# From the third tile on, two tiles mixed together on eight squares of the array

### Which function is being tuned?

```python
out = jnp.einsum('boi,bih->boh', agg_w, x) + agg_b[:, :, None]      # the mix, and y

qg, sg = _dynamic_quant(x_flat, inv_gate)                            # x_flat: y in bfloat16
qu, su = _dynamic_quant(x_flat, inv_up)
gate_out = _quant_gemm(qg, sg, w_gate, s_wgate)                      # 512 -> 256
up_out = _quant_gemm(qu, su, w_up, s_wup)
inter = jax.nn.silu(gate_out) * up_out                               # clipped to +-10, bfloat16
qi, si = _dynamic_quant(inter, inv_inter)
out = _quant_gemm(qi, si, w_down, s_wdown)                           # 256 -> 512
x = x + out
```

### What was edited?

Tiles 0 and 1 are mixed as before. From tile 2 on, an even tile c and the odd tile c + 1 are mixed together in the even step, by eight products. Tile c uses the diagonal squares; the rows of tile c + 1 lie turned by 32 partitions in a second buffer, so that quarter m of its output comes from the next group of 32 rows of the array, and goes to the other PSUM bank. Odd tiles from 3 on are therefore loaded turned, in two transfers (96 and 32 partitions), and a second time unturned at the end of the queue for the last sum. The mixing matrices of odd tiles are placed by separate copies. The eviction of y is as it was. The diff (declarations are left out):

```diff
@@ place_blocks @@
-        def place_blocks(copy, share, samples):
+        def place_blocks(copy, share, quarters):
             first, end = BLOCK_SHARES[share]
-            for s in samples:
-                src = agg_ps[s * C:(s + 1) * C, OG - 1 - s:OG - 1 - s + C]
-                last = copy(blocks_all[s * C:(s + 1) * C, first:end, :],
-                            src.rearrange("p o (t s) -> p t o s", s=G)[:, first:end, :, s])
+            for m in quarters:
+                weights = agg_ps[m * C:(m + 1) * C, OG - 1 - m:OG - 1 - m + C].rearrange("p o (t s) -> p t o s", s=G)
+                if end <= PAIRED:
+                    last = copy(blocks_all[m * C:(m + 1) * C, first:end, :], weights[:, first:end, :, m])
+                else:
+                    for odd in range(2):
+                        last = copy(blocks_all[m * C:(m + 1) * C, first + odd:end:2, :], weights[:, first + odd:end:2, :, (m - odd) % G])
             return last
 
         def slid_quarters(n):
@@ -268,6 +275,14 @@
         @block.sync
         def _(sp):
             def load_x(t):
+                if t >= PAIRED and t % 2:
+                    n = (t - PAIRED) // 2
+                    sp.dma_start(x_turned[C:, n, :], x_tiles[t][:P - C]).then_inc(x_turned_in[n], 16)
+                    sp.dma_start(x_turned[:C, n, :], x_tiles[t][P - C:]).then_inc(x_turned_in[n], 16)
+                else:
+                    sp.dma_start(x_sb[:, t, :], x_tiles[t]).then_inc(x_in[t], 16)
+
+            def load_x_again(t):
                 sp.dma_start(x_sb[:, t, :], x_tiles[t]).then_inc(x_in[t], 16)
 
             def load_wgu(n):
@@ -290,6 +305,9 @@
             sp.dma_start(row_sb[:, 3 * H:], rows[:, 3 * H:]).then_inc(glu_rows_in, 16)
             for t in range(4, T):
                 load_x(t)
+
+            for t in range(PAIRED + 1, T, 2):
+                load_x_again(t)
 
             for c in range(T - 1):
                 wait_tile(sp, res_done, c)
@@ -535,11 +553,14 @@
                 if has(s, "res") and s - LAG["res"] < T - 1:
                     c = s - LAG["res"]
                     wait_tile(dve, down_done, c)
+                    if c >= PAIRED and c % 2:
+                        dve.wait_ge(x_in[c], 16)
                     if c >= RES_BUFS:
                         dve.wait_ge(out_stored[c % RES_BUFS], 16 * (c // RES_BUFS))
                     nc.vector.scalar_tensor_tensor(out=res[:, c % RES_BUFS, :], in0=down_bank(c), scalar=inter_scale(scales, c),
                                                    in1=x_sb[:, c, :], op0=ALU.mult, op1=ALU.add).then_inc(res_done, 1)
             b = (T - 1) % RES_BUFS
+            dve.wait_ge(x_in[T - 1], 16)
             dve.wait_ge(out_stored[b], 16 * ((T - 1) // RES_BUFS))
             for n, half in enumerate(LAST_HALVES):
                 dve.wait_ge(last_down_done, n + 1)
@@ -587,19 +608,37 @@
                 last = nc.tensor.matmul(bias_ps[b * C:(b + 1) * C, :], top_half(mix[:, C * C:]), samples, start=True, stop=True)
             last.then_inc(bias_mm, 1)
 
-            def mix_tile(c):
+            def wait_blocks(c):
                 for n, (at, _) in enumerate(BLOCK_SHARES):
                     if c == at:
                         pe.wait_ge(blocks_dve, n + 1)
                         pe.wait_ge(blocks_act, n + 1)
+
+            def quarter(m):
+                return slice(m * C, (m + 1) * C)
+
+            def mix_tile(c):
+                wait_blocks(c)
                 pe.wait_ge(x_in[c], 16)
                 wait_tile(pe, y_done, c - 2)
-
-                for b in range(G):
-                    quarter = slice(b * C, (b + 1) * C)
-                    last = nc.tensor.matmul(mix_ps[c % 2][quarter, :], blocks_all[quarter, c, :], x_sb[quarter, c, :],
+                for m in range(G):
+                    last = nc.tensor.matmul(mix_ps[c % 2][quarter(m), :], blocks_all[quarter(m), c, :], x_sb[quarter(m), c, :],
                                             start=True, stop=True)
                 last.then_inc(mix_done, 1)
+
+            def mix_pair(c):
+                wait_blocks(c)
+                n = (c - PAIRED) // 2
+                pe.wait_ge(x_in[c], 16)
+                pe.wait_ge(x_turned_in[n], 2 * 16)
+                wait_tile(pe, y_done, c - 1)
+                for m in range(G):
+                    nc.tensor.matmul(mix_ps[0][quarter(m), :], blocks_all[quarter(m), c, :], x_sb[quarter(m), c, :],
+                                     start=True, stop=True)
+                    turned_m = quarter((m + 1) % G)
+                    last = nc.tensor.matmul(mix_ps[1][quarter(m), :], blocks_all[turned_m, c + 1, :], x_turned[turned_m, n, :],
+                                            start=True, stop=True)
+                last.then_inc(mix_done, 2)
 
             def turn_tile(c):
                 wait_tile(pe, qT_done, c - 2)
@@ -626,8 +665,8 @@
                         for i in range(IC):
                             last = nc.tensor.transpose(tri_ps[:, i * P:(i + 1) * P], rounded[:, i * P:(i + 1) * P], eye16)
                         last.then_inc(tri_done, 1)
-                    if has(s, "mix") and s > AHEAD:
-                        mix_tile(s)
+                    if has(s, "mix") and s > AHEAD and s % 2 == 0:
+                        mix_pair(s)
                     if has(s, "down") and s - LAG["down"] < T - 1:
                         c = s - LAG["down"]
                         wait_tile(pe, qiT_done, c)
@@ -670,8 +709,8 @@
 
             mix_tile(0)
             pe.wait_ge(bias_done, 1)
-            for c in range(1, AHEAD + 1):
-                mix_tile(c)
+            mix_tile(1)
+            mix_pair(2)
             turn_tile(0)
             pe.wait_ge(low_done, WGU_LOADS)
             pe.wait_ge(ones_done, 1)
```

More of the change, by code:

```diff
@@ L68, in adaln_ffn_kernel @@
     SLOTS = T + SCALE_I_SLOT
+    PAIRED = 2
     XS_BUFS, Y_BUFS, RES_BUFS, XI_BUFS = 3, 3, 3, 3
@@ L113, in adaln_ffn_kernel @@
         x_sb = sb("x_sb", [P, T, H])
+        x_turned = sb("x_turned", [P, (T - PAIRED) // 2, H])
         y = sb("y", [P, Y_BUFS, H], BF16)
@@ L162, in adaln_ffn_kernel @@
         x_in = [sem(f"x_in_{t}") for t in range(T)]
+        x_turned_in = [sem(f"x_turned_in_{n}") for n in range((T - PAIRED) // 2)]
         h_mm = sem("h_mm")
```

### What does the profiler show before the change?

How to read it: one execution, slowest core, us unless ns; L and a number is a source line. 1 busy time by engine, 2 the same in 40 slices (tenths; PEclk the granted TensorE clock), 3 DMA queues, 4 the chain that set the end, 5 groups by cost and what they waited for, 6 DMA issues and landing times.

```text
span 93.7 us, 1789 instructions
## 1 busy us (share of the span) xinstructions
PE 78.9 (84%) x579; PEld 39.5 (42%) x586; DVE 71.4 (76%) x157; ACT 70.3 (75%) x130; POOL 59.5 (63%) x57
## 2 busy tenths in 40 slices
PE   4899979954888899999999999999996979847730
PEld 1432732223343363635637364563735636423310
DVE  1086653776899879999999999999999999669340
ACT  6186373749999998998998999899899889651300
POOL 1000394945899996897989789798898952542000
PEclk9999999999999999999999999999999999999998
DMA  2999999997000003022020311203022020230342
GB/s 45 242 341 352 407 403 389 387 388 278 13 0 0 0 3 115 18 101 112 0 112 0 119 65 51 112 0 119 10 101 109 3 112 0 112 115 0 119 166 72
DMA packets 6491, 11.93 MB, mean 127 GB/s; under 512 B 752, under 2 KB 1264, under 8 KB 6480
## 3 DMA queue, kind: packets, MB, share of 16 engines
q1 hardware_dynamic: 6480, 11.79, 35.0%
HBM read 7.59 MB, written 4.19 MB: 126 GB/s over the span
## 4 chain that ended last, share of the span: by engine, by line
PE 61%; DVE 16%; ACT 9%; issue 5%; DMA 3%; POOL 2%; DVEq 0%; ACTq 0%; POOLq 0%
PE bank L639 18%; PE bank L600 14%; PE bank L657 10%; PE bank L612 6%; ACT xs L381 5%; DVE amax L515 5%; PE bank L556 4%; PE bank L582 3%; DMA cond<-cond_pack 3%; PE bank L627 2%; DVE glu L510 2%; DVE res L540 2%; ACT y L377 2%; POOL xs L342 2%; PE bank L667 2%
## 5 line engine op out<-in xcount | busy, mean ns | idle before, releaser
L342 POOL TENSOR_TENSOR xs<-y,row_sb 128x1024 f32<-128x1024 bf16 (+1 forms) x16 | 33.9, 2122 | 3.4 <-ACT y L377 3.4
L639 PE MATMUL bank<-wd,qiT 128*128 128x512 bf16 x83 | 21.4, 388 | 4.5 <-ACT qiT L408 3.5
L381 ACT ACTIVATE xs<-xs,rscales 128x512 f32<-128x512 f32 x31 | 20.8, 724 | 1.1 <-DVE rscales L439 1.1
L600 PE MATMUL bank<-x_sb,blocks_all 32*32 32x512 f32 x128 | 18.7, 676 | 0.5 <-DVE blocks_all L252 0.5
L515 DVE TENSOR_REDUCE amax<-xs 128x2 f32<-128x1024 f32 x15 | 18.2, 1212 | 0.8 <-POOL xs L342 0.8
L657 PE MATMUL bank<-wgu,qT 128*128 128x256 bf16 x128 | 17.2, 275 | 1.7 <-ACT qT L395 1.4
L335 POOL TENSOR_TENSOR glu<-glu,row_sb 128x256 f32<-128x256 f32 x16 | 11.6, 728 | 8.7 <-ACT glu L403 8.5
L639 PEld LDWEIGHTS bank<-wd,qiT 128*128 128x128 bf16 x90 | 7.4, 96 | 20.3 <-ACT qiT L408 12.5
L657 PEld LDWEIGHTS bank<-wgu,qT 128*128 128x128 bf16 x128 | 12.1, 96 | 8.7 <-ACT qT L414 2.1
L414 ACT ACTIVATE qT<-bank 128x1024 bf16<-128x1024 f16 x15 | 15.3, 1017 | 0.3 <-PE bank L612 0.2
L351 POOL TENSOR_TENSOR xi<-inter,row_sb 128x256 f32<-128x256 bf16 x16 | 10.8, 677 | 3.7 <-DVE inter L533 3.7
(11 more groups left out here) (64 smaller groups left out, 65.7 us busy)
## 6 DMA issues: line engine op xcount, KB each, us to landing
x_sb<-x SPq DMA_DIRECT2D x16, 256.0 KB, 9.6
out<-res SPq DMA_DIRECT2D x15, 256.0 KB, 2.0
wgu<-w_gate_up SPq DMA_DIRECT2D x2, 512.0 KB, 7.9
wd<-w_down SPq DMA_DIRECT2D x1, 512.0 KB, 6.0
row_sb<-rows SPq DMA_DIRECT2D x1, 512.0 KB, 7.9
mix<-mix_stack SPq DMA_DIRECT2D x1, 396.0 KB, 3.9
row_sb<-rows SPq DMA_DIRECT2D x1, 384.0 KB, 8.9
row_sb<-rows SPq DMA_DIRECT2D x1, 256.0 KB, 6.2
```

The costliest lines, as they stand in the source:

```text
L342: nc.gpsimd.tensor_tensor(xs[:, c % XS_BUFS, 0:halves], y[:, c % Y_BUFS, :].unsqueeze(1).broadcast_to((P, halves, H)), inv_gu[:, 0:halves] ...
L381: nc.scalar.activation(xs[:, c % XS_BUFS, half, :], xs[:, c % XS_BUFS, half, :], ACT.Copy, bias=ROUND_MAGIC, scale=gu_scale(rscales, c, ha ...
L600: last = nc.tensor.matmul(mix_ps[c % 2][quarter, :], blocks_all[quarter, c, :], x_sb[quarter, c, :], start=True, stop=True)
L639: last = nc.tensor.matmul(down_bank(c), qiT[:, c % 2, i, :], top_half(wd[:, n, i]), start=(n == 0 and i == 0), stop=(n == PARTS - 1 and i ...
```

### What were the times without the change?

| | |
|---|---|
| time, median of 3 runs | 95.61 us (95.38 to 96.77) |
| profiled execution | 95.5 us, of which the span in the trace is 93.7 us |
| TensorE (PE) busy | 78.9 us, 84% of the span |
| VectorE (DVE) busy | 71.4 us, 76% |
| ScalarE (ACT) busy | 70.3 us, 75% |
| GpSimd (POOL) busy | 59.5 us, 63% |
| mix (line 600) | 128 matmuls, 18.7 us busy, mean 676 ns |
| loads of x (line 271) | 16 of 256 KB, median 9.6 us to landing |
| bytes read from HBM | 7.59 MB |

### What did the forecast say?

It took a ring over two steps, through ScalarE's step and TensorE's even step with its mix, to bound the kernel at 8.06 us per two tiles. 95.6 + 0.6 (starts) - 0.2 (looseness) gave 96.0 us, range 94.2 to 99.0.

### Faster or slower?

Slower: a run takes 0.75% more time than it did.

The changed kernel took 96.06 us, the kernel before 95.28 us, medians of 20 runs each; the ratio is 1.0075, 95% interval 1.004 to 1.011. So the change neither gains nor loses 2%: it costs about 0.7 us. The profiled execution took 96.03 us with a span of 94.2 us, against 95.5 us and 93.7 us.

A forecast was written before the change was run, and what follows sets the result against it.

The forecast's parts named there:

- The eight products overlap: TensorE's mix: a pair's eight products overlap like one tile's four, removing a mix from odd steps, about 1 us per pair.
- The way to the other side that the prediction feared: TensorE's mix: squares sharing array rows don't run together, a pair takes 2 x 0.99 us, about 101.5 us; slower 0.28.
- The ring over two steps keeps its mix and its length: Gate and up, VectorE, ScalarE's step, TensorE's even step: at least 0.99 us of mix stays, 8.06 us per two tiles.
- The prediction's limit on any gain, 1.3 us: With a looser ring VectorE still sets 3.91 us per tile, so at most 0.12 us x 11 tiles is gained.
- Only the odd steps get shorter: The mix goes only from the ring through TensorE's odd steps, about 1 us per pair, not on the path that counts.
- Sixteen starts cost 0.1 us per pair, 0.6 us in all: TensorE's mix: sixteen instructions start instead of eight, an estimated 0.1 us more per pair, 0.6 us over six pairs.
- looseness gives 0.2 back: Ring over two steps: what looseness there is takes 0.2 us off the forecast time.
- The loads come early enough: Extra loads of x: they arrive in time; no cost was put on them.
- The first mixes have slack before the first transpose: Start of the kernel: the first mixes have slack ahead of the first transpose; no cost was put on them.
- the kernel before, put at 95.6: Starting time of the sum: 95.6 us, to which the forecast's terms were added.

### Why was the prediction right?

Main cause: two tiles still take 8.08 us (8.06 before). The pace is set by a ring of waits that closes after two steps, from gate and up through VectorE's gate product and ScalarE's step to TensorE's next even step, and the mix that was left lies in that even step. The change takes 0.99 us of work from the odd step alone, and there TensorE now waits 0.74 us ahead of the down product; the odd step got 0.20 us shorter and the even one 0.22 us longer.

- *The eight products overlap.* Right: all start within 0.05 us, and a pair takes 1.09 us where a tile took 1.06. The way to the other side that the prediction feared, a pair of twice 0.99 us and 101.5 us in all, did not happen.
- *The ring over two steps keeps its mix and its length.* Right. Gate and up of an even step, VectorE's gate product, ScalarE's whole next step, then TensorE's transposes, the mix, down, gate and up: 8.06 us were read from the trace before and forecast to stay, 8.08 measured. With every pair mixed twice the kernel took 101.39 us and 8.95 us per pair, although TensorE's busy time was only that of the kernel before; with the pairs' products left out the pace was 7.7 us per pair, VectorE's. The prediction's limit on any gain, 1.3 us, was too low: it took 3.91 us per tile from the first tile of the drain, and with those products left out VectorE took 3.82 to 3.87, which makes about 2 us.
- *Only the odd steps get shorter.* Right as to TensorE's work, but the prediction didn't say what became of it. In the odd step the mix had filled the time in which ScalarE does silu and evicts the inner transpose for the down product. Without it TensorE waits there, 0.74 us in each odd step, so the way round through TensorE's odd step is no shorter than the one through ScalarE: the chain of waits of the changed kernel goes by the first, that of the same kernel without its extra loads (mixed from the wrong rows, with the same work) by the second, both with 8.08 us per pair. The freed time can't simply be used elsewhere: with the pair issued behind gate and up of the odd step a pair took 8.47 us, and the kernel 98.08 us.
- *Sixteen starts cost 0.1 us per pair, 0.6 us in all; looseness gives 0.2 back.* Both terms were mis-sized: the period grew by 0.02 us per pair, about 0.1 us in all, and nothing was given back. That the total came so near (96.0 forecast, 96.06 measured) is luck: in the two traces the stretch from the row maxima of tile 1 to the last sum is 69.3 us in both, so the rise doesn't come from these terms, and the kernel before, put at 95.6, measured 95.28 in the longer comparison.
- *The loads come early enough.* Right once the pipeline runs: with and without them a pair takes 8.08 us. At the start it isn't always so. In two of the five traces of kernels with the extra loads the first pair waited for the turned rows of tile 3, 2.04 us (in the kernel with every pair mixed twice) and 2.25 us (in the one with the pair moved behind gate and up); in the first of them that load is on the chain of waits. In the changed kernel's own trace it waited 0.89 us for ScalarE's eviction of y instead.
- *The first mixes have slack before the first transpose.* Just: in the changed kernel's trace the first pair ended at 19.43 us, and the rows for the first transposes were ready at 19.48. These transposes then took 1.05 us in place of 0.40 and 0.41, so a lead of 0.2 us at the start was lost.

What stays open is where the 0.7 us of the medians come from. In the two traces they lie outside the 69.3 us, and the traced executions differ behind the last sum, 4.0 us to the end against 3.5, but that tail was 3.1 to 4.0 us in the traces of kernels with the extra loads and 3.3 to 3.5 in those without, so one trace of each doesn't settle it. The kernel with the loads alone (95.74 us) and the one with pairs alone (95.84 us), beside 95.38 us of the kernel before, don't separate the two either. Nor does any run test whether the first pair's wait for turned rows, which the trace of the changed kernel doesn't have, makes up the difference in other executions.

### What carries over to other kernels?

Where one engine is busy all the time, don't take its busy time for the bound: follow two steps of the pipeline round through the other engines, and ask whether the work that you shorten stands on that ring in every step, or only in the one that you leave as it is. An engine that works in order also needs work to fill the time in which another engine prepares its next operand; take that work away, or move it, and the wait appears in its place. A kernel with the work left out (here 94.2 us) tells before the change is built about how much there is to gain; read its pace per tile and its granted clock too (here 0.64 for 12 us, 1.00 in the changed kernel), since the time alone can then give too small a gain.

### What did the runs show of the hardware?

- Eight float32 products on 32x32 squares, two in each group of rows and two in each group of columns, writing two PSUM banks, take 1.09 us, as good as four on the diagonal (1.06).
- The start varies from one execution to the next by more than the change did. The 36 matmuls that blend the matrices took 2.88 or 2.89 us in four of the eight traces, those of the kernel before and of the changed one among them, and 1.91 or 1.92 us in the other four, and nothing was changed there. Tile 1's row maxima came at 20.9 to 21.0 us in the former, at 19.3 to 20.3 us in the latter (19.45 in the kernel without the extra loads). The rows give a mean granted clock of 1.00 for 9 to 17 us in the four with the slower matmuls, which are not explained by it; three of the four with the faster ones have 0.79 there, so part of that stretch was granted the lower level of 1.2 GHz. The Trainium skill, "TensorE: Matmul & The Clock Gate", Part 1, says that the point at which the clock rises varies with where the kernel's first matmuls fall; no run here was made to test that.
